# Feed-forward v1 product in plain fp32 by 64 rows with its bias in gelu, prefix tiles three and four singly, wv split by halves

**Trace summary.** The page is one execution under the profiler, slowest core; times in us unless marked ns, Lnnn a source line. Parts: engine busy times, 40 slices in busy tenths (PEclk is TensorE's granted clock), DMA queues, the critical chain, the costliest instruction groups (busy, mean ns, idle before and its releaser), DMA issues.

```text
span 76.2 us, 1410 instructions; the slowest of 8 cores (75.0 to 76.2 us)
## 1 busy us (share of the span) xinstructions
PE 70.0 (92%) x506; PEld 58.4 (77%) x506; DVE 51.5 (68%) x124; ACT 42.6 (56%) x100; POOL 26.6 (35%) x47
## 2 busy tenths in 40 slices
PE   4995999999998899999999999999999999989930
PEld 4994797869884788998989996889996686587700
DVE  0744586997799999899751988479997692230550
ACT  5020543868829799998930007998338468556000
POOL 5604358444049009950000001985023206900000
PEclk9999999999999999999999999999999999999999
DMA  0897989999830000000000000000000000000052
GB/s 1 192 136 143 206 329 376 307 232 216 182 114 0 0 4 0 0 4 9 0 0 0 0 0 0 0 9 0 0 0 0 0 0 4 9 0 0 0 184 91
DMA packets 3143, 5.24 MB, mean 69 GB/s; under 512 B 496, under 2 KB 1920, under 8 KB 3136
## 3 DMA queue, kind: packets, MB, share of 16 engines
q1 hardware_dynamic: 2960, 5.11, 26.0%
q10 hardware_dynamic: 176, 0.03, 0.4%
HBM read 4.62 MB, written 0.52 MB: 68 GB/s over the span
## 4 chain that ended last, share of the span: by engine, by line
PE 77%; DVE 5%; DMA 5%; POOL 5%; issue 2%; ACT 1%; SPq 0%; POOLq 0%
PE bank L708 6%; DMA x_pre<-x_pre_dram 5%; PE bank L868 5%; PE bank L710 5%; PE bank L709 5%; PE bank L908 5%; PE bank L955 4%; PE bank L826 4%; PE bank L775 4%; POOL wv_lo L267 4%; PE bank L968 3%; PE bank L945 3%; PE bank L721 3%; PE bank L878 3%; PE bank L730 3%; PE bank L844 3%
## 5 line engine op out<-in xcount | busy, mean ns | idle before, releaser
L968 PE MATMUL bank<-zeros 128*128 128x128 f32 x54 | 8.5, 321 | 1.1 <-POOL zeros L248 1.1
L968 PEld LDWEIGHTS bank<-zeros 128*128 128x128 f32 x54 | 8.0, 233 | 1.4 <-POOL zeros L248 1.1
L364 ACT ACTIVATE sq<-bank 128x128 f32<-128x128 f32 x16 | 4.2, 292 | 7.5 <-PE bank L878 7.4
L631 DVE SCALAR_TENSOR_TENSOR gate<-bank,rrms,gate 128x128 f32<-128x128 f32 x16 | 4.5, 344 | 1.9 <-POOL rrms L311 1.3
L309 POOL TENSOR_TENSOR meansq<-ssq,eps_sum 128x4 f32<-128x4 f32 x4 | 0.8, 200 | 14.2 <-ACT sq L364 14.2
L315 POOL TENSOR_TENSOR rstd<-var,neg_half 128x1 f32<-128x1 f32 x4 | 2.3, 571 | 8.6 <-DVE var L647 8.6
L609 DVE COPY_PREDICATED probs<-causal,bank 128x512 f32<-128x512 uint32 x4 | 2.7, 736 | 3.0 <-PE bank L868 2.5
L945 PE MATMUL bank<-lowT_own,v_hi 128*128 128x256 f32 x16 | 4.1, 294 | 0.3 <-DVE lowT_own L657 0.3
L908 PE MATMUL bank<-wo,wg 128*128 128x256 f32 x16 | 4.2, 386 | 0.0
L267 POOL TENSOR_TENSOR wv_lo<-wv,wv_hi 128x1024 fp32r<-128x1024 f32 x1 | 2.8, 2761 | 4.1 <-DVE after L515 4.1
L311 POOL TENSOR_TENSOR rrms<-meansq,neg_half 128x4 f32<-128x4 f32 x4 | 4.0, 1008 | 0.3
(11 more groups left out here) (182 smaller groups left out, 207.9 us busy)
## 6 DMA issues: line engine op xcount, KB each, us to landing
x_pre<-x_pre_dram SPq DMA_DIRECT2D x4, 128.0 KB, 4.4
x_own<-x_own_dram SPq DMA_DIRECT2D x2, 256.0 KB, 6.6
wv<-wv_dram SPq DMA_DIRECT2D x1, 512.0 KB, 8.2
wg<-wg_dram SPq DMA_DIRECT2D x1, 512.0 KB, 9.5
wo<-wo_dram SPq DMA_DIRECT2D x1, 512.0 KB, 12.2
v<-v_dram SPq DMA_DIRECT2D x1, 512.0 KB, 13.4
out<-x_pre SPq DMA_DIRECT2D x4, 128.0 KB, 2.0
wk<-wk_dram SPq DMA_DIRECT2D x1, 256.0 KB, 7.1
```

What stands on the lines that cost most here:

```text
L364: s = act.activation(sq[:, hh, e], banks[SCORE_BANK[pair][hh]][:, e], ACT.Square, accum_out=ssq[:, j, 2 * m + hh:2 * m + hh + 1])
L631: yj = dve.scalar_tensor_tensor(out=y[:, j, e], in0=banks[SCORE_BANK[pair][hh]][:, i * dv:(i + 1) * dv], scalar=rrms[:, j, 2 * m + hh:2 * ...
L968: mm(banks[WARM_BANK][:, 0:P], zeros[:, :], zeros[:, :], start=True, stop=True)
```

**Timings so far.**

| what | value |
| --- | --- |
| median of 3 runs | 77.94 us (77.47 to 78.26) |
| time of the profiled execution | 77.95 us |
| its span, slowest core (all cores) | 76.2 us (75.0 to 76.2) |
| PE busy | 70.0 us, 92%, 506 instructions |
| DVE busy | 51.5 us, 68%, 124 |
| ACT busy | 42.6 us, 56%, 100 |
| POOL busy | 26.6 us, 35%, 47 |
| chain that ended last: PE | 77% |
| granted clock of the cores | 0.993 to 1.0 |
| HBM read / written | 4.62 / 0.52 MB |

**Reference program.**

```python
x = x + attn(layernorm(x), ...)          # gated linear attention, 4 heads, chunks of 64
x = x + ffn(layernorm(x), ...)
# x: (4, 1024, 256) float32; in attn: q, k, v, gate projections of 256 -> 256/256/512/512, out 512 -> 256
# gk = log_sigmoid(x @ gk_w1 @ gk_w2 + gk_b2) / 16, cumulated within a chunk
def ffn(x, U1, V1, b1, U2, V2, b2):      # ranks 64, 1024 hidden
    P = jnp.einsum('bsd,dr->bsr', x, U1)
    H = jax.nn.gelu(jnp.einsum('bsr,rf->bsf', P, V1) + b1)
    Q = jnp.einsum('bsf,fr->bsr', H, U2)
    return jnp.einsum('bsr,rd->bsd', Q, V2) + b2
```

**Change tried.** Three parts. First, in the feed-forward, V1 is no longer split: the rank product's result is copied once as plain fp32 (ScalarE for the first block, VectorE for the second), and for each of the eight chunks two plain fp32 matmuls of 64 rows, one on each half of the partitions, write 128 tokens each to two neighbouring PSUM banks. gelu takes one chunk at a time from both banks, with b1 as its bias; b1 comes with the small pack, its own load and the preparation of its rows are gone. The second block's hidden product comes ahead of the last contraction of the first block, and VectorE takes the transposes of tiles 2 and 3. Second, prefix tiles three and four get their statistics, normalisation and transposes' copies singly, the variance's epsilon is added on VectorE, and one filler matmul goes. Third, wv's high and low part are made by halves. The diff, cut to its core:

```diff
+        twin = {i: ctx.enter_context(nc.psum_tensor(f"bank{i}{i + 1}", [P, 2, 512], F32)) for i in (0, 3, 6)}
+        single = {i: ctx.enter_context(nc.psum_tensor(f"bank{i}", [P, 512], F32)) for i in (2, 5)}
+        banks = [single[i] if i in single else twin[i][:, 0, :] if i in twin else twin[i - 1][:, 1, :] for i in range(8)]
...
-        XT_BANKS = ((5, 6), (0, 1))
+        XT_PIECES = (((5, 0, 2), (6, 2, 2)), ((0, 0, 2), (1, 2, 1), (5, 3, 1)))
+        XT_BANKS = tuple(tuple(piece[0] for piece in pieces) for pieces in XT_PIECES)
+        HALF = T // 2
...
-        H_BANK = (3, 4, 1, 0)
-        LOW2_BANK, FF_BANK = (2, 6), (7, 5, 2, 3)
+        H_BANK = ((3,) * 4 + (0,) * 4, (3,) * 2 + (0,) * 3 + (6,) * 3)
+        LOW2_BANK, FF_BANK = (2, 5), (7, 6, 2, 3)
...
+        def hidden_place(pair, c):
+
+            home = H_BANK[pair]
+            at = (c - home.index(home[c])) * P
+            return twin[home[c]][:, :, at:at + P], PAIRS * (FC * pair + FC - home[::-1].index(home[c]))
...
-            load("b1", b1[RF:, :, :], b1_d)
...
+            def value_weight_lo(k):
+                pool.wait_ge(hi_of["wv"], k + 1)
+                pool.tensor_tensor(split["wv"][1][:, k, :], raw["wv"][:, k, :], split["wv"][0][:, k, :].bitcast(F32), ALU.subtract).then_inc(lo_of["wv"], 1)
+
+            def norm_rstd(g, js, n):
+
                 at = slice(js[0], js[-1] + 1)
-                pool.tensor_tensor(var[g][:, at], mv[g][:, at, 1], eps[:, 0:len(js)], ALU.add).then_inc(var_done[g], 1)
-                pool.wait_ge(var_done[g], js[-1] // 2 + 1)
+                pool.wait_ge(var_done[g], n)
                 pool.tensor_tensor(rstd[g][:, at], var[g][:, at], neg_half[:, at], ALU.pow).then_inc(rstd_done[g], 1)
...
-            norm_rstd(PRE, (0, 1))
-            norm_rstd(PRE, (2, 3))
-            pool.wait_ge(rstd_done[PRE], 2)
+            norm_rstd(PRE, (0, 1), 1)
+            norm_rstd(PRE, (2,), 2)
+            norm_rstd(PRE, (3,), 3)
+            norm_rstd(OWN, (0, 1), 1)
+            pool.wait_ge(rstd_done[PRE], 3)
+            pool.wait_ge(rstd_done[OWN], 1)
...
-            norm_rstd(OWN, (0, 1))
-            norm_rstd(OWN, (2, 3))
+            norm_rstd(OWN, (2, 3), 2)
             pool.wait_ge(xn_rest, 2)
             weight_lo("wq")
+            value_weight_lo(0)
             pool.wait_ge(after_done, MC)
-            weight_lo("wv")
+            value_weight_lo(1)
...
-            def first_low_high(pair):
-                act.wait_ge(p_ps, pair + 1)
-                for i in range(2):
-                    j = 2 * pair + i
-                    act.activation(pT[0:RF, j * P:(j + 1) * P], banks[P_BANK[pair]][i * RF:(i + 1) * RF, 0:P], ACT.Copy).then_inc(pT_hi, 1)
-
-            def first_low_again(pair):
-                t = slice(pair * PT, (pair + 1) * PT)
-                act.wait_ge(pT_hi, 2 * pair + 2)
-                act.activation(pT_one[0:RF, t], pT[0:RF, t].bitcast(F32), ACT.Copy).then_inc(pT_again, 1)
-
-            def gelu(pair, bs):
-
-                for b in bs:
-                    act.wait_ge(h_ps, 4 * pair + b + 1)
-                    act.activation(flat(hT[pair][:, 2 * b:2 * b + 2, :]), banks[H_BANK[b]][:, :], ACT.Gelu_apprx_tanh).then_inc(gelu_done, 1)
+                               ACT.Copy).then_inc(x2nT_done[0], 1)
+
+            def take_rank():
+                act.wait_ge(p_ps, 1)
+                act.activation(pT[:, 0, :], banks[P_BANK[0]][:, 0:P], ACT.Copy).then_inc(pT_done[0], 1)
+
+            def gelu(pair, cs):
+
+                for c in cs:
+                    h, count = hidden_place(pair, c)
+                    act.wait_ge(h_ps, count)
+                    act.activation(hT[pair][:, c, :].rearrange("p (i t) -> p i t", i=PAIRS), h, ACT.Gelu_apprx_tanh, bias=b1[:, c:c + 1]).then_inc(gelu_done, 1)
+
+            def value_weight_hi(k):
+                act.wait_ge(in_of["wv"], 16)
+                act.activation(split["wv"][0][:, k, :], raw["wv"][:, k, :], ACT.Copy).then_inc(hi_of["wv"], 1)
...
-            take_xT(PRE, (1,))
+            take_xT(PRE, (1, 2))
...
+            value_weight_hi(0)
             take_low(OWN)
-            weight_hi("wv")
+            value_weight_hi(1)
...
-            weight_hi("v1")
...
-            first_low_high(0)
-            first_low_again(0)
-            take_x2nT(2)
-            gelu(0, range(4))
-            take_x2nT(3)
-            first_low_high(1)
-            first_low_again(1)
-            gelu(1, range(4))
+            take_rank()
+            gelu(0, range(FC))
+            gelu(1, range(FC))
...
+                dve.tensor_scalar(var[g][:, at], mv[g][:, at, 1], EPS, None, ALU.add).then_inc(var_done[g], 1)
...
-            norm_moments(PRE, (2, 3))
-            norm(PRE, (2, 3), 2, xn_done[PRE])
+            norm_moments(PRE, (2,))
+            norm_moments(PRE, (3,))
+            norm(PRE, (2,), 2, xn_done[PRE])
+            norm(PRE, (3,), 3, xn_done[PRE])
             norm_moments(OWN, (0, 1))
-            rest_xT(PRE, (0, 1))
+            rest_xT(PRE, (0, 1, 2))
...
-            def hidden_bias():
-
-                dve.wait_ge(in_of["b1"], 16)
-                dve.tensor_copy(flat(split["v1"][1][RF:, :, :]), flat(b1[RF:, :, :])).then_inc(bias_hi, 1)
-                dve.wait_ge(bias_hi, 1)
-                dve.tensor_tensor(flat(split["v1"][1][REST:, :, :]), flat(b1[REST:, :, :]), flat(split["v1"][1][REST:, :, :]).bitcast(F32),
-                                  ALU.subtract).then_inc(bias_lo, 1)
-                dve.wait_ge(consts, 1)
-                dve.tensor_copy(pT_one[RF:, :], one[RF:, :].to_broadcast([P - RF, T])).then_inc(ones_done, 1)
...
-            def first_low(pair):
-                for i in range(2):
-                    j = 2 * pair + i
-                    dve.wait_ge(pT_hi, j + 1)
-                    dve.tensor_tensor(pT[RF:, j * P:(j + 1) * P], banks[P_BANK[pair]][i * RF:(i + 1) * RF, 0:P],
-                                      pT[0:RF, j * P:(j + 1) * P].bitcast(F32), ALU.subtract).then_inc(pT_done, 1)
+            def take_x2nT(j):
+                dve.wait_ge(x2nT_ps, j + 1)
+                dve.tensor_copy(x2nT[:, :, j * P:(j + 1) * P], banks[X2NT_BANK[j]][:, 0:KC * P].rearrange("p (k t) -> p k t", k=KC)).then_inc(x2nT_done[1], 1)
+
+            def take_rank():
+                dve.wait_ge(p_ps, 2)
+                dve.tensor_copy(pT[:, 1, :], banks[P_BANK[1]][:, 0:P]).then_inc(pT_done[1], 1)
...
-            hidden_bias()
-            hidden_lo()
...
-            first_low(0)
             second_moments(3)
+            take_x2nT(2)
             second_norm(3)
-            first_low(1)
+            take_x2nT(3)
+            take_rank()
...
-                split_ready(name)
+                if name == "wg":
+                    split_ready(name)
                 for k in ks:
+                    if name == "wv":
+                        pe.wait_ge(hi_of[name], k + 1)
+                        pe.wait_ge(lo_of[name], k + 1)
...
-                split_ready("v1")
-                pe.wait_ge(bias_lo, 1)
-                pe.wait_ge(ones_done, 1)
-
-            def hidden(pair, bs):
-
-                pe.wait_ge(pT_done, 2 * pair + 2)
-                pe.wait_ge(pT_again, pair + 1)
-                t = slice(pair * PT, (pair + 1) * PT)
+
+            def hidden(pair, cs):
+
+                pe.wait_ge(pT_done[pair], 1)
+                for c in cs:
+                    if pair > 0 and c in (0, 2):
+                        pe.wait_ge(gelu_done, FC // 2 * (c // 2 + 1))
+                    for i in range(PAIRS):
+                        rows = slice(i * RF, (i + 1) * RF)
+                        mm(hidden_place(pair, c)[0][:, i, :], v1[rows, c, :], pT[rows, pair, :], start=True, stop=True).then_inc(h_ps, 1)
+
+            def contract(pair, bs):
+
                 for b in bs:
-                    if pair > 0:
-                        pe.wait_ge(gelu_done, b + 1)
-                    for i in range(2):
-                        h = banks[H_BANK[b]][:, i * PT:(i + 1) * PT]
-                        mm(h, split["v1"][0][:, 2 * b + i, :], pT[:, t], start=True, stop=False)
-                        s = mm(h, split["v1"][1][:, 2 * b + i, :], pT_one[:, t], start=False, stop=True)
-                    s.then_inc(h_ps, 1)
-
-            def contract(pair, bs):
-
-                for b in bs:
-                    pe.wait_ge(gelu_done, 4 * pair + b + 1)
+                    pe.wait_ge(gelu_done, FC * pair + 2 * b + 2)
...
-            warm_up(3)
+            warm_up(2)
...
-            hidden(0, range(4))
+            hidden(0, range(FC))
             contract(0, (0,))
             transpose_x2n(3)
             contract(0, (1,))
             first_rank(1)
-            contract(0, (2, 3))
-            hidden(1, range(4))
+            contract(0, (2,))
+            hidden(1, range(FC))
+            contract(0, (3,))
```

More of the change, by code:

```diff
@@ L47 @@
 GROUPS = P // LOW
-REST = RF + 32
 SCALE = float(dk) ** -0.5
@@ L54, with build @@
```

(110 more changed lines are left out.)

**After the run.** The edit saved 1.5% of the run time.

The kernel after takes 76.66 us (median of 4, 76.46 to 77.09) against 77.90 us for the kernel before (4 runs, 77.47 to 78.26): ratio 0.9846, 95% interval 0.9814 to 0.9878, or 1.2 us faster. A second measurement, beside other runs of before, gave 0.9831 (0.9801 to 0.9860). The profiled execution of after took 77.09 us, its span is 75.4 us (cores 73.5 to 75.4; before 75.0 to 76.2). I forecast 76.6 us. Executions that ran over 1.5% longer than the fastest of their kernel are left out of all times and ratios here (two near 79 us of the kernel before, one of 84.43 us with the feed-forward part alone).

The account below looks back on a forecast made before the run. TensorE, busy 92% of the span, was taken as the bound. Start and wv gave 0.9 us, less 0.1 us lost in the middle, plus 0.5 us feed-forward: 1.3 us off 77.94, 76.6 us, between 75.8 and 77.4 us 8 times in 10.

Parts of the forecast that it names:

- wv: Before the first value product: making wv's low half by halves removes TensorE's whole idle wait for GpSimd, 0.56 us.
- the feed-forward: Feed-forward stage: copies ahead of the second hidden product go, a contraction moves behind it, gelu grows; 0.5 us left as gain.
- 0.35 us for the prefix: At the start: variance moved from GpSimd to VectorE, 0.15 us, and one filler matmul removed, 0.2 us.
- let 0.1 us go there: Middle of the kernel: 0.1 us of the 0.9 us gained earlier gets lost, as other engines may not follow.
- 0.15 us for the variance on VectorE: At the start: the variance leaves GpSimd, where it took 0.19 us and a hand-over; counted as 0.15 us.
- 0.2 us for a filler matmul: At the start: one filler matmul goes, worth 0.2 us if the singly normalised tiles arrive in time.
- the two 64-row products of a pair overlap: Feed-forward hidden product: products cost the same as before; eight pairs of that shape took 1.99 us in the scores.
- the rival in which they run one after the other: Feed-forward: pairs do not overlap, each block's hidden stage grows 1.7 us, gelu starves, kernel takes 79.5 us; slower given 0.06.
- gelu grows to 3.0 us: Feed-forward: gelu goes from four tiles in 2.06 us to eight, 3.0 us at 0.38 us per 256-wide copy.
- let the second hidden product start 0.9 us earlier: Feed-forward, after the second rank product: one 128x128 copy replaces the copies, so the hidden product starts 0.9 us earlier.
- let gelu end about when the contraction needs it: Feed-forward: the longer gelu starts earlier too, so it ends about when the contraction needs it, leaving 0.5 us.

**Why the prediction came out right, and which of its terms did not.**

The change took 1.2 us off 77.9 us (ratio 0.9846, interval 0.9814 to 0.9878); 76.6 us was forecast and 76.66 us measured. The total was right, but two terms of the sum were mis-sized in opposite directions, wv by 0.26 us too little and the feed-forward by 0.23 us too much. That these nearly cancel is luck. A third, 0.35 us for the prefix, is not resolved in the time.

**Main cause: the wait for the low part of wv.** TensorE had stood still ahead of its first value product until GpSimd had subtracted all of wv, which GpSimd began only when VectorE's scan was done. Made by halves, the first half runs in idle stretches of ScalarE and GpSimd 2.7 us ahead of the second, and the second is ready 0.5 us before TensorE even comes for the first. With this part alone the kernel took 76.86 us in place of 77.69 us, ratio 0.9903 (0.9874 to 0.9932), two thirds of the gain, and TensorE's wait of 0.56 us was gone. Whether it would do as well to leave wv whole and only put its subtraction ahead of GpSimd's wait for the scan was not tried. The prediction took 0.56 us for it, the idle time in the wait's row. Measured on every core, the stretch from the prefix's gates to the first value product got 0.71 us shorter and the one behind it 0.11 us, 0.82 us together (the mean span of the cores fell by 0.70 us, 0.60 to 0.80). The row's idle time is counted from the modelled end of the last matmul, which overlaps the next: the last four matmuls and the wait took 1.64 us from start to start, and 0.92 us for the same four without the wait. Besides, the first value matmul after the pause needed 0.31 us to the next start instead of 0.23 us. The mis-sized term is thus the wait, taken at 0.56 us from its row and worth 0.82 us.

**Nothing was lost in the middle.** The prediction let 0.1 us go there. The 34.6 us from the first value product to the feed-forward are the same in all kernels measured, within 0.06 us on every core, but for those 0.11 us. No wait of TensorE for VectorE or ScalarE appeared there.

**The prefix part.** The prediction counted 0.15 us for the variance on VectorE and 0.2 us for a filler matmul. The stretch from the first transposes to wk's first product did shrink, by 0.2 us, but put alone into the kernel before, the part brought nothing (ratio 1.001, 0.998 to 1.004), and taken out of the kernel after it cost 0.12 us, which the intervals do not resolve. What failed is the step that lets both terms reach the time of the slowest core. On the average core they do, though only with the wait for wv gone: without the prefix part the mean span of the 8 cores was 0.37 us longer (0.19 to 0.55), near the 0.35 us forecast, while in the kernel before the part changed it by nothing (0.06 us longer, -0.08 to 0.21). Why it needs the other parts is not shown. One reason that a term of the start can be lost is seen in the traces: a faster hand-over on GpSimd matters only where the normalised tiles are what the first transposes wait for. On one core of the kernel after the tiles were normalised at 6.60 us, and TensorE finished its fillers and came at 7.91 us.

**The feed-forward.** That the two 64-row products of a pair overlap was right: sixteen took 2.06 us, against 1.99 us for the scores of the same shape, and that settles the rival in which they run one after the other. (Its price did not add up: two stages of 1.7 us more on 76.6 us are 80.0 us, not 79.5.) That gelu grows to 3.0 us was right: 3.02 us. By the Trainium skill, "ScalarE: Activation LUTs", What ACT_TABLE_LOAD costs, an ACTIVATE with a per-partition bias takes about 280 ns and 0.833 ns for each element, 493 ns for 256; the trace has 488 ns, so it agrees. But the stretch was to give 0.5 us and gave 0.27 us (11.31 to 11.04 us on the median core), and the kernel with this part alone has a ratio of 0.9978 (0.9948 to 1.0008). The mis-sized step is the one that let the second hidden product start 0.9 us earlier: the gap of 1.14 us between the end of the second rank product and the hidden product was read as waiting for copies, when TensorE filled most of it with contractions and stood idle for 0.30 us. Nor does the step add up by itself, as 0.9 us less the contraction of 0.5 us that moves behind is 0.4 us. The hidden product came 0.71 us earlier against the first block's, of which 0.50 us is the contraction that moved behind it. What remained is about that 0.30 us of idle time: the stretch shrank by 0.27 us, and so did the mean span of the cores (0.14 to 0.40) with this part alone.

**A condition that the prediction named only in passing.** It let gelu end about when the contraction needs it. With the moved contraction put back ahead of the hidden product, the stretch took 11.43 us (one execution, 11.43 to 11.45 us on its cores), longer than before the change, and the weight loads of three of the last four contractions waited 1.27 us in all for gelu, against 0.39 us for one in the kernel after. Without the new order the smaller gelu tiles, 3.02 us for what had taken 2.06 us, would have turned the feed-forward's gain into a loss of 0.12 us.

**The sum.** In the traces 0.82 us (wv) and 0.27 us (feed-forward) are 1.09 us. The kernel with these two parts and without the prefix part was measured: 76.59 us against 77.6 us, ratio 0.9853 (0.9830 to 0.9876), 1.1 us off. So these two parts are nearly the whole of the 1.2 us, and the rest, 0.1 to 0.2 us, lies within the noise of the time.

**What to carry to other kernels.**

Price a wait of TensorE from start to start, against the pitch of the same matmuls, from one start to the next, where nothing waits; the idle time in the profile's row was 0.56 us where the wait was worth 0.82 us. A gap between two dependent products is only worth its idle part, not the other work that fills it. If a change splits an activation into more and smaller ones, move independent matmuls into the time that it grows by. And where the slowest core changes from one execution to the next, compare the mean span of the cores too: it showed parts of 0.27 and 0.37 us that the time left open.

**What the runs showed of the hardware beyond that.**

**A VectorE cast and a GpSimd subtraction seem to take turns.** VectorE in the timeline of after, two casts of the same size, and the second of them in before:

```profile
22.41 0.67 DVE L561 CAST xn_pre_hi<-xn_pre 128x1024 fp32r<-128x1024 f32 x1
23.00 1.79 DVE L485 CAST wg_hi<-wg 128x1024 fp32r<-128x1024 f32 x1
```

```profile
22.52 2.89 DVE L477 CAST wg_hi<-wg 128x1024 fp32r<-128x1024 f32 x1
```

GpSimd's second half of wv runs from 22.58 to 24.24 us beside them and takes 1.66 us, where the first half, with no cast beside it, took 1.30 us. The second cast ends 0.55 us after the subtraction. In before the subtraction ran from 22.09 to 24.85 us and the same cast took 2.89 us, from 22.52 to 25.41 us, again ending 0.56 us behind it. So the second cast hardly gets on until the subtraction is over. The first cast, which starts 0.17 us ahead of the subtraction, takes its 0.67 us all the same, and the subtraction loses 0.36 us. All cores agree: the second cast took 2.88 to 2.90 us beside the whole subtraction, on the 24 cores of the three kernels with wv in one piece, and 1.78 to 1.80 us beside the half in the kernels with halves. It was not tested by itself. By the Trainium skill, "GPSIMD Engine Reference", Specifications, GpSimd shares its SBUF interfaces with VectorE and contends with VectorE instructions in a 2-port perf mode or with two SBUF inputs; the traces agree that the two get in each other's way, and whether this cast ran in such a mode no run here shows. Counted from the first transposes, the cast ends 1.24 us earlier with the smaller pieces (16.51 against 17.75 us), though TensorE did not wait for it.

**The fillers' pace at the start differs from core to core.** TensorE in three stretches of after, on core 5 and then on core 7. Behind the stretch stand its length, TensorE's busy time with the number of matmul records, the granted clock, the share of the DMA engines and their GB/s:

```profile
4.00:5.00 1.00, 1.00 (x6) 1.00 0.85 243
5.00:6.00 1.00, 1.00 (x7) 1.00 1.46 90
6.00:7.00 1.00, 1.00 (x7) 1.00 0.49 139
```

```profile
4.00:5.00 1.00, 1.00 (x7) 1.00 0.85 255
5.00:6.00 1.00, 1.00 (x11) 1.00 0.33 64
6.00:7.00 1.00, 1.00 (x11) 1.00 0.79 199
```

The same fillers on zeros, started at 1.06 us on every core, go at 6 or 7 records a microsecond and then at 11 or more, while the column of the granted clock says full speed throughout. Core 7 has changed pace by the stretch from 5 to 6 us, core 5 not by that from 6 to 7 us. With that and the landing of the first tokens, the first transposes start between 6.7 and 8.3 us over the cores of one execution of after, and between 6.7 and 7.7 us in before. This scatter is larger than the parts studied here, which is why they were measured from the first transposes on.
